# Decoder layer on one core: the first two turns reordered, the last v1 passes moved behind the third set of transposes

## The diff under test

The diff, cut to its core, with the engine of each part named:

```diff
 # POOL: the masking of k2 moves here from DVE
+            def key_pairs(q):
+                pool.wait_ge(k2T_c, q + 1)
+                keys = RA["k2"][:, :].rearrange("p (k t) -> p k t", k=KT)
+                for n in range(2):
+                    mask = cst[:, 2 * DK1 + n:2 * DK1 + n + 1].unsqueeze(2).to_broadcast([P, KT, P])
+                    last = pool.tensor_tensor(kT2[:, :, n, :], keys, mask, ALU.mult)
+                last.then_inc(rT_r["k2"], 1)
...
                 if nx is not None and sq is not None:
                     rope_sum("k1", nx)
+                if sq is not None:
+                    key_pairs(sq)
 # PE
+            V1_STEPS = [(a, w, j) for a, w in ((z1T_h, WHI["v1"]), (z1T_h, WLO["v1"]), (z1T_l, WHI["v1"])) for j in range(KT)]
+            V1_SPLIT = 10
...
                 if has_c:
                     pe.wait_ge(zT_hi[2], cq + 1)
+                    if has_n:
+                        pe.wait_ge(zT_hi[1], nx + 1)
+                        pe.wait_ge(zT_lo[1], nx + 1)
                     project(PA, z2T_h, z2T_l, "q2", ...)
...
+                if is_first(cq):
+                    project(TC, cxT_h, cxT_l, "kv2", CKT, slice(D, 2 * D)).then_inc(pj["v2"], 1)
                 if has_c:
                     pe.wait_ge(rot["q2"], cq + 1)
                     transpose4(PA, columns(RA["q2"])).then_inc(rT_d["q2"], 1)
                 if has_s:
                     transpose_prob("1", sq)
-                if has_c:
+                if has_c and not is_first(cq):
                     ...
                     project(TC, cxT_h, cxT_l, "kv2", CKT, slice(D, 2 * D)).then_inc(pj["v2"], 1)
...
                 if has_n and has_c:
                     project_q1(nx)
+                if is_first(sq):
+                    transpose_q1(nx)
+                    project_k1(nx)
                 if has_s:
                     pe.wait_ge(cn_r[1], sq + 1)
                     project(PC, cn_h, cn_l, "o1", ...)
                 if has_c:
                     transpose_prob("2a", cq)
-                if has_n:
-                    (q1 transposes)
+                if has_n and has_c:
+                    transpose_q1(nx)
...
                     scores2("2b")
+                if has_n and has_c:
+                    project_k1(nx)
+                if has_c:
                     attend2("2a")
                 if has_n:
-                    project(PA, z1T_h, z1T_l, "k1", KT).then_inc(pj["k1"], 1)
                     if has_s:
                         pe.wait_ge(x1_r, sq + 1)
-                    project(PC, z1T_h, z1T_l, "v1", KT).then_inc(pj["v1"], 1)
+                    project_v1(range(V1_SPLIT))
                 (k2 transposes, k1 transposes)
                 if has_c:
                     transpose_prob("2b", cq)
+                if has_n:
+                    project_v1(range(V1_SPLIT, len(V1_STEPS))).then_inc(pj["v1"], 1)
+                if has_s:
+                    pe.wait_ge(z_r[2], sq + 1)
+                    pe.wait_ge(k2T_c, sq + 1)
+                    transpose4(TC, columns(z2)).then_inc(zT_d[2], 1)
                 if nz is not None:
-                    pe.wait_ge(v1_r, nx + 1)
-                    transpose_z1(nz)
-                if has_s:
-                    pe.wait_ge(z_r[2], sq + 1)
-                    pe.wait_ge(rT_r["k2"], sq + 1)
-                    transpose4(TC, columns(z2)).then_inc(zT_d[2], 1)
+                    pe.wait_ge(rT_r["k1"], nx + 1)
+                    transpose_z1(nz, PA)
 # ACT: in the turn of sequence 0 the copy of q1 comes ahead of a weight split; later turns copy v1 last
                 if has_c:
                     exponentials("2b", cq)
-                if has_n:
-                    (copy of v1)
+                if is_first(nx):
+                    copy_v1(nx)
...
-                if nz is not None:
-                    z1T_high(nz)
                 if has_s:
                     act.wait_ge(zT_d[2], sq + 1)
                     nc.scalar.activation(flat(z2T_h), TC[:, :], ACT.Copy).then_inc(zT_hi[2], 1)
+                if nz is not None:
+                    z1T_high(nz, PA if has_s else PC)
+                if has_n and has_s:
+                    copy_v1(nx)
 # DVE
                 if is_first(sq):
                     rope("k2", sq, PB, DK2, *axial(sq), 1.0)
+                    context1(sq)
                 if nz is not None:
                     statistics(1, xA, nz)
...
-                if has_s:
+                if has_s and has_c:
                     context1(sq)
...
+                if is_first(sq):
+                    rope("k1", nx, PA, DK1, cos1, sin1, 1.0)
+                    split_low(["q2"])
+                if is_first(cq):
+                    split_low(["o2"])
                 if has_s:
                     add_self(sq)
...
                 if has_s:
                     normalise(2, x1A, z2, sq)
-                if is_first(cq):
-                    split_low(["o2"])
-                if has_s:
-                    key_pairs(sq)
-                if is_first(sq):
-                    split_low(["q2"])
+                if has_s:
+                    dve.wait_ge(rT_d["k2"], sq + 1)
+                    nc.vector.tensor_copy(RA["k2"][:, :], TC[:, :]).then_inc(k2T_c, 1)
                 if has_c:
                     even_copies("2b", cq)
                 if has_c:
                     row_sums2(cq)
-                if nz is not None and has_s:
-                    z1T_low(nz)
                 if has_s:
                     dve.wait_ge(zT_hi[2], sq + 1)
                     low(z2T_l, TC[:, :], z2T_h, zT_lo[2])
+                if nz is not None and has_s:
+                    z1T_low(nz, PA)
```

More of the change, by code:

```diff
@@ L237, in attention_phase @@
         rT_r = {n: sem(f"{n}T_ready") for n in NAMES}
+        k2T_c = sem("k2T_copied")
         v1_r, v2_r = sem("v1_ready"), sem("v2_ready")
@@ L575, in columns, with transpose_z1, project_v1 @@
                 return lambda j: t[:, j * P:(j + 1) * P]
-            def transpose_z1(q):
+            def transpose_z1(q, dst=PC):
                 pe.wait_ge(z_r[1], q + 1)
-                transpose4(PC, columns(z1)).then_inc(zT_d[1], 1)
+                transpose4(dst, columns(z1)).then_inc(zT_d[1], 1)
+            V1_STEPS = [(a, w, j) for a, w in ((z1T_h, WHI["v1"]), (z1T_h, WLO["v1"]), (z1T_l, WHI["v1"])) for j in range(KT)]
+            V1_SPLIT = 10
+            def project_v1(steps):
+                for n in steps:
+                    a, w, j = V1_STEPS[n]
+                    last = nc.tensor.matmul(PC[:, :], a[:, j, :], w[:, j, :], start=(n == 0), stop=(n == len(V1_STEPS) - 1))
+                return last
             def project_q1(nx):
@@ L583, in project_q1, with transpose_q1, project_k1 @@
                 project(PA, z1T_h, z1T_l, "q1", KT, lo_ready=(zT_lo[1], nx + 1)).then_inc(pj["q1"], 1)
+            def transpose_q1(q):
+                pe.wait_ge(rot["q1"], q + 1)
+                transpose4(PA, columns(RA["q1"])).then_inc(rT_d["q1"], 1)
+            def project_k1(q):
+                pe.wait_ge(rT_r["q1"], q + 1)
+                project(PA, z1T_h, z1T_l, "k1", KT).then_inc(pj["k1"], 1)
             def first_projections():
@@ L661, in turn @@
                     transpose_prob("2a", cq)
-                if has_n:
-                    pe.wait_ge(rot["q1"], nx + 1)
-                    transpose4(PA, columns(RA["q1"])).then_inc(rT_d["q1"], 1)
+                if has_n and has_c:
+                    transpose_q1(nx)
                 if has_s and has_c:
@@ L677, in turn @@
                 if has_n:
-                    pe.wait_ge(rT_r["q1"], nx + 1)
-                    project(PA, z1T_h, z1T_l, "k1", KT).then_inc(pj["k1"], 1)
                     if has_s:
                         pe.wait_ge(x1_r, sq + 1)
-                    project(PC, z1T_h, z1T_l, "v1", KT).then_inc(pj["v1"], 1)
+                    project_v1(range(V1_SPLIT))
                 if has_s:
@@ L814, in flat, with z1T_high @@
                 return t[:, :, :].rearrange("p k t -> p (k t)")
-            def z1T_high(q):
+            def z1T_high(q, src=PC):
                 act.wait_ge(zT_d[1], q + 1)
-                nc.scalar.activation(flat(z1T_h), PC[:, :], ACT.Copy).then_inc(zT_hi[1], 1)
+                nc.scalar.activation(flat(z1T_h), src[:, :], ACT.Copy).then_inc(zT_hi[1], 1)
             def exponentials(u, q, banks=range(G)):
@@ L878, in split_ffn_piece, with copy_q1 @@
                 nc.scalar.activation(ffn["hi"][n], ffn["raw"][n], ACT.Copy, bias=-ZERO_POINT).then_inc(f_hi, 1)
+            def copy_q1(q):
+                act.wait_ge(rT_d["q1"], q + 1)
+                nc.scalar.activation(flat(qT1), PA[:, :], ACT.Copy).then_inc(rT_r["q1"], 1)
             def odd_copies(u, q):
@@ L883, in odd_copies, with copy_v1 @@
                     nc.scalar.activation(probT[:, c, :, :].rearrange("p g t -> p (g t)"), S[c][:, :], ACT.Copy).then_inc(pTo_r[kind(u)], 1)
+            def copy_v1(q):
```

(19 more changed lines are left out.)

## The computation

```python
x = x + attn(layernorm(x))            # 16 heads of 32, rotary, causal; weights Wq, Wk, Wv, Wo
x = x + xattn(layernorm(x), ctx, pos) # 32 heads of 16, axial rotary; k, v = split(ctx @ Wkv); @ Wout + bout
x = x + ffn(layernorm(x))             # silu(gate) * up, then down; integer weights times a scale per row
```

## Baseline

| | before |
|---|---|
| time, median of 3 runs | 1701.49 us (1700.03 to 1701.97) |
| the profiled execution: its own time / its span | 1700.37 us / 1698.5 us |
| PE busy | 1642.9 us, 97% |
| DVE busy | 1169.8 us, 69% |
| ACT busy | 972.5 us, 57% |
| POOL busy | 488.3 us, 29% |
| mean granted PE clock | 0.992 |
| PE busy in 0 to 20, 20 to 40, 40 to 60, 60 to 80 us | 8.71, 14.99, 16.22, 16.86 us |
| granted clock in 40 to 60, 60 to 80 us | 0.91, 0.83 |
| PE busy in 700 to 1100 us | 396.83 of 400 us |

### Its profile

One profiled execution on the slowest core, in us unless ns is written; L12 is line 12 of the kernel. 1 busy time (PEld: TensorE's weight loads), 2 busy tenths in 40 slices (PEclk: granted clock), 3 DMA queues, 4 the chain that ended last, 5 costly groups with the idle time before them and its releaser, 6 DMA issues. The chain is left out here.

```text
span 1698.5 us, 40584 instructions
## 1 busy us (share of the span) xinstructions
PE 1642.9 (97%) x14624; PEld 1291.6 (76%) x14624; DVE 1169.8 (69%) x2113; ACT 972.5 (57%) x3822; POOL 488.3 (29%) x473
## 2 busy tenths in 40 slices
PE   5899999999999999999999999998999999999997
PEld 4677777777777777777777777776788888888885
DVE  7688887888878878888788887786744444344332
ACT  5577776777767777677677776775432222222221
POOL 4233443334433344333433334331011011011011
PEclk9899999999999999999999999998999999999999
DMA  6011111101011011101111001021520220120110
GB/s 212 29 31 31 36 30 53 30 30 36 30 53 30 30 36 30 53 30 30 36 32 51 30 30 38 18 74 42 195 75 1 74 74 3 71 74 13 61 50 26
DMA packets 55097, 80.98 MB, mean 48 GB/s; under 512 B 4880, under 2 KB 25488, under 8 KB 55056
## 3 DMA queue, kind: packets, MB, share of 16 engines
q1 hardware_dynamic: 55056, 80.43, 14.5%
HBM read 63.63 MB, written 16.78 MB: 47 GB/s over the span
## 5 line engine op out<-in xcount | busy, mean ns | idle before, releaser
L828 ACT ACTIVATE prob<-bank,nmax 128x128 f32<-128x128 f32 x1536 | 540.1, 408 | 174.3 <-DVE nmax L1039 171.3
L828 ACT ACTIVATION_READ_ACCUMULATOR prob<-bank,nmax 128x1 f32 x1536 | 381.7, 249 | 0.0
L1039 DVE TENSOR_REDUCE nmax<-bank 128x4 f32<-128x512 f32 x380 | 236.1, 683 | 78.2 <-PE bank L526 70.4
L1425 PE MATMUL fbank<-shared,piece_hi 128*128 128x512 f32 x1152 | 280.3, 394 | 0.0
L1425 PEld LDWEIGHTS fbank<-shared,piece_hi 128*128 128x128 f32 x1152 | 215.8, 187 | 53.2
L399 POOL TENSOR_TENSOR rope_buf<-rope_buf 128x512 f32<-128x512 f32 x128 | 167.1, 1306 | 190.4 <-DVE rope_buf L994 190.3
L502 PE MATMUL bank<-shared,z1T_h 128*128 128x512 f32 x768 | 203.5, 407 | 4.1 <-ACT shared L811 2.6
L1577 DVE SCALAR_TENSOR_TENSOR h<-fbank,su_c,sil 128x512 f32<-128x512 f32 x88 | 66.0, 750 | 200.7 <-PE fbank L1425 199.0
L502 PEld LDWEIGHTS bank<-shared,z1T_h 128*128 128x128 f32 x768 | 140.8, 190 | 41.3 <-issue 8.9
L1511 ACT ACTIVATE sil<-fbank,sg_c 128x512 f32<-128x512 f32 x88 | 60.5, 687 | 173.5 <-PE fbank L1425 172.2
L1517 ACT ACTIVATE h_h<-h 128x512 fp32r<-128x512 f32 x88 | 55.6, 632 | 175.9 <-DVE h L1577 175.9
(11 more groups left out here) (161 smaller groups left out, 2942.3 us busy)
## 6 DMA issues: line engine op xcount, KB each, us to landing
xA<-in_x SPq DMA_DIRECT2D x32, 256.0 KB, 3.2
xB<-in_x SPq DMA_DIRECT2D x32, 256.0 KB, 3.1
x_scratch<-x SPq DMA_DIRECT2D x32, 256.0 KB, 2.0
shared_loaded<-x_scratch SPq DMA_DIRECT2D x8, 1024.0 KB, 7.7
xr<-x_scratch SPq DMA_DIRECT2D x8, 1024.0 KB, 5.6
out<-xr SPq DMA_DIRECT2D x8, 1024.0 KB, 4.3
cx<-in_ctx SPq DMA_DIRECT2D x32, 128.0 KB, 2.2
range_window<-in_wg SPq DMA_DIRECT2D x27, 112.0 KB, 2.0
```

Source lines behind the costliest of these rows:

```text
L828: last = nc.scalar.activation(prob[:, c, i, :], S[c][:, i * P:(i + 1) * P], ACT.Exp, bias=nmax[:, c, i:i + 1], accum_out=rs[:, h:h + 1])
L1039: nc.vector.tensor_reduce(out=nmax[:, c, :], in_=S[c][:, :].rearrange("p (g k) -> p g k", g=G), op=ALU.max, axis=AX, negate=True).then_inc ...
L1425: last = nc.tensor.matmul(dst[:, :], w[:, k, cols], z[:, k, :], start=(n == 0), stop=(n == len(passes) * KT - 1))
```

## A guess before measuring

TensorE (PE), 97% busy, was taken to bound the kernel, with time to win from its idle gaps: 1701.5 - 8 (first turns) - 3.5 (loop) = 1690 us, range 1683 to 1697.

## Timing with the edit

Run time stayed within half a per cent, down by 0.44%.

| | before | after |
|---|---|---|
| time, median of 6 runs each | 1701.86 us (1700.03 to 1703.40) | 1694.87 us (1692.18 to 1695.60) |
| ratio after to before | | 0.9956, 95% interval 0.9943 to 0.9969 |
| the profiled execution: its own time / its span | 1700.37 / 1698.5 us | 1692.18 / 1690.3 us |
| mean granted PE clock, profiled execution | 0.992 | 0.993 |
| PE busy in 0 to 100 us | 74.78 us | 78.19 us |

What follows compares the result with a forecast made beforehand.

Steps and rivals of the forecast that it cites:

- first turns: Start of the kernel: projections fill PE's idle gaps; 4 us, 2 us and 2 us, together 8 us.
- loop: Some 28 loop turns: PE's wait for probability copies vanishes, less new costs; 0.05 to 0.2 us a turn, 3.5 us.
- the turn of sequence 0: Gap of 3.92 us ahead of the output projection: k1's projection, about 2.8 us, goes in; 4 us gained.
- the residual sum now stands behind a 2.28 us weight split: First turn, VectorE: the value passes wait for the sum behind a 2.3 us split, so the gap is not all won.
- v2's projection in a gap of 3.14 us: Second turn, ahead of the q2 transposes: v2's projection goes in; 2 us, with less time at the lower clock.
- the shorter wait of 1.44 us for the masked keys: Third gap, PE idle for the key pairs: it waits for one copy, not two masked ones; 2 us gained.
- two value passes cover the wait of 0.30 us: Loop, ahead of the first scores: two passes behind the transposes give about 0.47 us of cover; the wait should vanish.
- a new wait of 0.1 to 0.2 us for the k1 transposes: Loop: k1 transposes come 0.47 us sooner and wait 0.1 to 0.2 us for GpSimd's sum.
- up to 0.1 us for a switch: Loop: a second switch between transposes and wide matmuls may cost up to 0.1 us more.
- the masks of k2 are off the path on GpSimd: Loop: moving k2's masking from VectorE to GpSimd is off the path; the keys are read twelve microseconds later.

## Looking back

### Why the prediction of 1690 us came close to the measured 1694.9 us

The forecast was 1701.5 - 8 (first turns) - 3.5 (loop) = 1690 us, range 1683 to 1697. The measured 1694.87 us lies in the range, on its slow side: 7.0 us of gain instead of 11.5. The main cause of the gain is that PE stands idle for less time in the first two turns, where projections now run in its gaps. In the traces these turns give 5.8 us of the lead. With them changed and the loop's order undone the kernel took 1697.16 us, a ratio of 0.9964 to the kernel before (0.9953 to 0.9975), against 0.9956 (0.9943 to 0.9969) for the whole change. Of the 4.5 us that are missing, 2.4 are in the turn of sequence 0 and 1.8 in the last part. The 3.3 us of the loop came out near its 3.5, but by luck in part, as its terms were others than those forecast.

**The turn of sequence 0, where k1's projection goes into a gap of 3.92 us: forecast 4 us, measured 1.6 us. This is the step that failed.** It was seen that the residual sum now stands behind a 2.28 us weight split on DVE and that the v1 passes wait for it, but the 4 us are as much as the whole gap, so nothing was taken off for it. PE waited 2.94 us there, and the next eight passes ran partly at the lower clock (granted 0.76 in 47 to 54 us), 3.09 us instead of 2.13. With the split moved behind the copy of k2, the turn fell from 28.72 to 26.03 us and the scores of sequence 2 started 2.2 us earlier, so about that much was lost in this place (one trace of each; the medians, 1693.63 and 1694.87 us, are closer than the runs scatter). Only taking the split from in front of the residual was not enough: put right behind the statistics, it held GpSimd's tiny power step for 2.53 instead of 0.55 us, the k1 transposes waited 2.06 us, and the turn stayed at 28.88 us.

**The turn of sequence 1, forecast 2 us for v2's projection in a gap of 3.14 us and 2 us for the shorter wait of 1.44 us for the masked keys: measured 4.2 us together.** v2's six passes left 1.32 us of the gap and a new wait of 1.12 us, and the work behind it stayed at full clock. With v2 put back behind the transposes, the wait was 2.72 us, the granted clock of 62 to 72 us was 0.83 instead of 1.00, and the turn was 1.80 us longer. So 1.8 of the 4.2 us are shown to be v2's place. The other 2.4 us are read from the trace alone: the wait of 1.44 us for the masked keys and one of 0.57 us behind it are gone.

**Loop, forecast 3.5 us over some 28 turns: measured 3.3 us over 28, but not by the sum that was written.** That two value passes cover the wait of 0.30 us is right: with all twelve passes ahead of the transposes, 30 waits of 9.2 us in all came back, the turn grew from 35.11 to 35.45 us and the kernel took 1703.33 us, ratio 1.0006. The forecast then charged a new wait of 0.1 to 0.2 us for the k1 transposes and up to 0.1 us for a switch. That wait of PE for GpSimd's sum isn't in the changed kernel, because k1's projection was moved ahead of the attention products, which the forecast had overlooked. The move is itself paid for with two more changes between wide passes and small products, 0.20 us a turn (35.45 against 35.25 us, with no passes behind the transposes in either). With the move undone, the wait of 0.19 us came up and the turn stayed at 35.11 us. So a wait of 0.19 us was exchanged for 0.20 us of switches. From the turn of 35.23 us, the cover gives about 0.32 us (0.42 us less from the z transposes to the scores, 0.10 us paid for cutting the projection in two) and the switches take 0.20: 35.11.

That the masks of k2 are off the path on GpSimd is right: with the old order of PE's work the loop turn took 35.25 us with the masks moved and 35.23 before.

**Not forecast at all: the last part.** 1.8 us of the lead went between the last scores of group 1 and the feed-forward phase, 0.7 us of it in one wait with no releaser in the trace and about 0.9 us in one group of scores at the lower clock. With the loop's order undone this part took 65.94 us, as before the change, against 67.72 us in the changed kernel and 66.8 to 69.1 us in the five other variants. Why the clock fell there is open. The length of the waits doesn't tell: with the last two v1 passes alone put back ahead of the transposes, the waits ahead of these scores were those of before (0.35, 1.67 and 0.43 us), and the scores took 2.04 us instead of 1.15 all the same.

```profile
1142.00 2.04 PE L537 MATMUL bank<-kT,qT 32*128 32x256 f32 x16 [0.43 <-DVE probT L1090]
```

The turn of sequence 30 and the feed-forward phase gave 0.3 and 0.6 us that weren't forecast. A further 1.2 us is only the difference between the profiled executions (8.2 us apart) and the medians (7.0 us): the changed kernel's other five runs had a mean granted clock of 0.991 or 0.992 where the profiled one had 0.993. Which stretch was slower in them can't be seen.

### What to carry to other kernels

Before counting a gap as filled, follow the chain that the filler's successor waits for: the passes that leave the place behind a wait were themselves cover for the next one, and a bulk operation on another engine's queue can stand ahead of it. A wait of a few tenths in every turn can be covered by cutting a long accumulation and placing its last passes there, but count the switches between array shapes that each move adds. Put one-off bulk work on VectorE where neither PE nor a short GpSimd step is due beside it.

### What the runs showed of the hardware

**VectorE and GpSimd hold each other up.** A VectorE subtraction of two SBUF tensors, 128x2048, ran its 2.28 us undisturbed, while the GpSimd step started beside it took 2.53 instead of 0.55 us, and two masks 4.01 instead of 2.04 us. With GpSimd first it was the other way: in the changed kernel a one-column VectorE step with two SBUF inputs, started at 42.19 us, took 1.24 us beside a GpSimd subtraction that had started at 42.12 and ended at 43.42; the same step at 520.21 us, with GpSimd idle, took 0.21. The VectorE copies of probabilities out of PSUM took 1.29 us for two while GpSimd masked keys, as they do beside no GpSimd work. The Trainium skill, "SBUF — State Buffer", section "Who interferes with whom", says that a VectorE instruction with two SBUF inputs contends with a GpSimd instruction that reads SBUF, and that the one which issues second is blocked until the first ends. By these rows the trace agrees.

**A change of array shape on PE cost about 0.1 us at each of these edges.** Eight passes that follow the scores (32-row products) take 1.97 us from start to start of the next group, where eight that follow other passes take 1.87; four that precede the attention products take 1.03 instead of 0.93. Both edges together are the 0.20 us of k1's place. Two passes between 64-row transposes and full-size ones take 0.57 us instead of 0.47. Going from passes to full-size transposes costs nothing that can be seen (0.93 us for four). The Trainium skill, "TensorEngine Tiling (Array Packing)", section "Key Properties", says that changing the tiling mode drains the engine; the trace agrees in that each such change costs time, and the price is the one above.

**The clock fell behind idle stretches of different lengths.** In the first turns it fell behind waits of 3.92 and 3.14 us in the kernel before, 2.94 us in the changed one, 2.72 us with v2 put back behind the transposes and 2.06 us with the weight split behind the statistics (granted 0.66 to 0.83 of full speed in the stretches behind them, a mix of the levels 1.2 and 2.4 GHz) and stayed at 1.00 behind 1.32 us in the changed one. With the weight split moved behind the copy of k2, and no wait over 0.78 us between 38 and 54 us, it stayed at 1.00 from 47 to 54 us. In the last part the same waits of 0.35, 1.67 and 0.43 us were followed by the full clock in the kernel before (scores of 1.15 us) and by the lower one with the last two v1 passes alone put back ahead of the transposes (2.04 us). So the length of a wait doesn't settle by itself which level follows.
